# Edge sums of a graph network layer: comparing targets straight from PSUM, and marking the first of equal targets with a weight column

**Profile.** One profiled execution on the slowest core, in us unless ns is written; L12 is line 12 of the kernel. 1 busy time (PEld: TensorE's weight loads), 2 busy tenths in 40 slices (PEclk: granted clock), 3 DMA queues, 4 the chain that ended last, 5 costly groups with the idle time before them and its releaser, 6 DMA issues.

```text
span 1629.2 us, 37042 instructions
## 1 busy us (share of the span) xinstructions
PE 1592.4 (98%) x8289; PEld 1363.3 (84%) x8289; DVE 1462.3 (90%) x4870; ACT 1295.9 (80%) x2152; POOL 992.9 (61%) x549
## 2 busy tenths in 40 slices
PE   8999999999999999999999999999999999999994
PEld 7899888888888888888888888888888888888883
DVE  8799689999998999999899999989999988888986
ACT  3255788888888888888888888888888888888883
POOL 5337888888888888788888878888888200000000
PEclk9599999999999999999999999999999999999997
DMA  6754334545445454444545444454544323223222
GB/s 241 280 178 95 63 51 90 97 97 93 94 94 97 89 95 97 92 93 95 97 89 96 97 92 93 96 96 90 96 98 90 89 87 88 81 85 90 83 65 67
DMA packets 263536, 162.74 MB, mean 100 GB/s; under 512 B 172883, under 2 KB 230722, under 8 KB 263502
## 3 DMA queue, kind: packets, MB, share of 16 engines
q1 hardware_dynamic: 97102, 151.84, 32.1%
q0 software_dynamic: 166400, 10.51, 12.7%
HBM read 81.23 MB, written 80.19 MB: 99 GB/s over the span
## 4 chain that ended last, share of the span: by engine, by line
PE 95%; DVE 3%; DMA 1%; issue 0%; ACT 0%; SPq 0%; DVEq 0%; ACTq 0%
PE bank L619 11%; PE bank L620 11%; PE bank L621 11%; PE bank L604 6%; PE bank L578 6%; PE bank L582 6%; PE bank L580 6%; PE bank L581 6%; PE bank L579 6%; PE bank L606 6%; PE bank L605 5%; PE bank L631 5%; PE bank L513 5%; PE bank L591 4%; PE bank L492 3%; DVE h L788 2%
## 5 line engine op out<-in xcount | busy, mean ns | idle before, releaser
L459 POOL DMA_INDIRECT node_sums<-sums_out,rows_out x400 | 903.2, 2258 | 211.3 <-issue 204.4
L719 ACT ACTIVATE h<-bank,b_col 128x500 f32<-128x500 f32 x400 | 270.8, 677 | 196.0 <-PE bank L621 196.0
L1000 DVE TENSOR_TENSOR h_lo<-h,h_hi 128x500 fp32r<-128x500 f32 x400 | 270.3, 678 | 125.5 <-ACT h_hi L724 122.6
L620 PE MATMUL bank<-h_lo,w_hi 128*128 128x500 f32 x800 | 311.2, 389 | 0.0
L621 PE MATMUL bank<-h_hi,w_lo 128*128 128x500 f32 x800 | 311.2, 389 | 0.0
L619 PE MATMUL bank<-h_hi,w_hi 128*128 128x500 f32 x800 | 311.0, 389 | 0.0
L724 ACT ACTIVATE h_hi<-h 128x500 fp32r<-128x500 f32 x400 | 249.1, 623 | 16.2
L950 DVE TENSOR_SCALAR out_rows<-y_rows,mean,rstd 125x128 f32<-125x128 f32 x800 | 255.5, 374 | 1.1 <-DMA out<-out_rows 1.0
L692 ACT ACTIVATE h<-bank,b_col 128x500 f32<-128x500 f32 x400 | 247.6, 673 | 2.6 <-PE bank L582 1.8
L978 DVE TENSOR_TENSOR h_lo<-h,h_hi 128x1000 fp32r<-128x1000 f32 x200 | 240.1, 1200 | 10.1 <-ACT h_hi L709 9.7
L709 ACT ACTIVATE h_hi<-h 128x1000 fp32r<-128x1000 f32 x200 | 208.2, 1041 | 0.0
(11 more groups left out here) (105 smaller groups left out, 2942.4 us busy)
## 6 DMA issues: line engine op xcount, KB each, us to landing
x_in<-xT SPq DMA_DIRECT2D x200, 250.0 KB, 4.8
out<-out_rows SPq DMA_DIRECT2D x200, 250.0 KB
node_sums<-out_rows SPq DMA_DIRECT2D x30, 625.0 KB, 8.0
agg_in<-node_sums SPq DMA_DIRECT2D x200, 93.8 KB
edges<-edge_rows SPq DMA_DIRECT2D x50, 187.5 KB
node_sums<-sums_out,rows_out POOLq DMA_INDIRECT x400, 4.8
yT<-target_rows SPq DMA_DIRECT2D x2, 195.3 KB
w_raw<-W SPq DMA_DIRECT2D x1, 256.0 KB, 4.5
```

What stands on the lines that cost most here:

```text
L459: nc.gpsimd.indirect_dma_start(table, bass.IndirectOffsetOnAxis(ap=rows_out[:, b, u:u + 1], axis=0), sums_out[:, b, u, :], None, bounds_ch ...
L620: nc.tensor.matmul(o, w2_hi[:, t, cols], h1_lo[:, d, t, :], start=False, stop=False)
L719: nc.scalar.activation(h2[:, m, :], l2_ps[m][:, 0:GROUP], ACT.Silu, bias=b2_col[:, m:m + 1]).then_inc(h2_ready, 1)
L1000: nc.vector.tensor_tensor(h2_lo[:, d, m, :], h2[:, m, :], h2_hi[:, d, m, :].bitcast(F32), ALU.subtract).then_inc(h2_lo_ready, 1)
```

**Timings so far.**

| what | before |
|---|---|
| time, median of 3 runs | 1720.69 us (1635.42, 1720.69, 1721.39) |
| span of the profiled execution | 1629.2 us |
| busy share of the span: PE, DVE, ACT, POOL | 98%, 90%, 80%, 61% |
| mean granted TensorE clock | 0.982 |
| PE in the chain that ended last | 95% |
| last sums of the edge stage end, first matmul of the node stage (L591) starts | 173.73 us, 174.91 us |
| GpSimd idle before the first copy of sums (L441) | 50.3 us |
| node_sums writes of zeros | x30, 625.0 KB each |
| edges<-edge_rows loads | x50, 187.5 KB each |

**Task.**

```python
dst = jnp.minimum((100000 * uniform(50000) ** 2.0).astype(int32), 99999)   # then sorted
agg_edge = segment_sum(edge_attr_48, dst, num_segments=100000)             # (100000, 48)
collected = concatenate([x, agg_edge], axis=1)                             # (100000, 176)
h = silu(collected @ W1 + b1)          # 256
h = silu(h @ W2 + b2)                  # 256
delta = h @ W3 + b3                    # 128
out = layernorm(x + (x + delta), axis=-1)
```

**Patch.**

- VectorE compares half a chunk (4 tiles, 500 columns) in one instruction, straight from PSUM and without the mask; ScalarE's copy of the targets is gone.
- The edge rows get a 49th column, which ScalarE fills for each chunk with a weight that is a power of two and falls with the partition. The summing matmul gives its sum over equal targets; this sum is compared with 2.5 times the edge's own weight, and an edge whose sum is larger goes to a spare row.
- ScalarE makes the selecting matrix of each chunk (`select_chunk`), which VectorE did before.
- TensorE does each spreading matmul once; the repeats are gone.
- The 30 writes of zeros are issued 3 to every four loads of edges instead of 5.
- The set-up parts lie over 22 chunks instead of 14, and the first 16 tiles come in another order.

```diff
-ZERO_PER_FOUR = 5
-CHUNK_PARTS = {2: (0, 1), 3: (2, 3), 4: (), 5: (), 6: (4,), 7: (5,), 8: (6,), 9: (7,), 10: (8,), 11: (9,),
-               12: (), 13: (10, 11), 14: (), 15: (12, 13)}
-PART_CHUNKS = len(CHUNK_PARTS)
-RANGES_CHUNK, REACH_CHUNK, NEED_CHUNK = 4, 11, 13
+ZERO_PER_FOUR = 3
+FIRST_ORDER = (0, 3, 6, 1, 4, 7, 2, 5, 8, 11, 14, 9, 12, 15, 10, 13)
+EDGE_COLS = EDGE_DIM + 1
+HALF = CHUNK // 2
+CHUNK_PARTS = {2: (0,), 3: (1,), 4: (2,), 5: (3,), 7: (4,), 8: (5,), 12: (6,), 13: (7,), 14: (8,), 15: (9,),
+               18: (10, 11), 21: (12, 13)}
+PART_CHUNKS = 22
+RANGES_CHUNK, REACH_CHUNK, NEED_CHUNK = 5, 16, 19
+TOP_EXP = 127 + 62
...
-        edges = sb("edges", [EDGE_TILE, tiles, EDGE_DIM])
+        edges = sb("edges", [128, tiles, EDGE_COLS])
...
-            nc.gpsimd.memset(lower[:], 1.0).then_inc(lower_made, 1)
+            nc.gpsimd.iota(first_exp[:], [[0, 1]], base=TOP_EXP, channel_multiplier=-1,
+                           allow_small_or_imprecise_dtypes=True).then_inc(firsts_made, 1)
...
+            pool.wait_ge(firsts_made, 1)
+            nc.gpsimd.tensor_scalar(first_bits[:], first_exp[:], float(1 << 23), None, ALU.mult).then_inc(firsts_made, 1)
...
+            pool.wait_ge(firsts_made, 2)
+            nc.gpsimd.tensor_scalar(first_over[:], first_bits[:].bitcast(F32), 2.5, None, ALU.mult).then_inc(firsts_made, 1)
...
-            def spread_targets(c, b, times=3):
-                pe.wait_ge(selected, c + 1)
+            def spread_half(c, b, n):
+                if n == 0:
+                    pe.wait_ge(selected, c + 1)
+                half = slice(n * HALF * EDGE_TILE, (n + 1) * HALF * EDGE_TILE)
+                nc.tensor.matmul(t_row_ps[2 * b + n][0:EDGE_TILE, 0:HALF * EDGE_TILE], select[:, b, :],
+                                 target_parts[:, half], start=True, stop=True).then_inc(spread, 1)
+            def spread_next(c, b):
                 for n in range(2):
-                    if not isinstance(c, int) or c > 1:
-                        pe.wait_ge(t_row_ready, 2 * c + n - 3)
-                    half = slice(n * (CHUNK // 2) * EDGE_TILE, (n + 1) * (CHUNK // 2) * EDGE_TILE)
-                    for _ in range(times if n == 0 else 1):
-                        last = nc.tensor.matmul(t_row_ps[2 * b + n][0:EDGE_TILE, 0:CHUNK // 2 * EDGE_TILE],
-                                                select[:, b, :], target_parts[:, half], start=True, stop=True)
-                    last.then_inc(spread, 1)
+                    pe.wait_ge(matched, 2 * c + n + 1)
+                    spread_half(c + 2, b, n)
...
-            def sum_chunk(c, b, k=None):
-                if isinstance(c, int):
-                    pe.wait_ge(edges_landed[c % 4], 16 * (c // 4 + 1))
-                else:
-                    pe.wait_ge(edges_landed[k], 4 * (c - k) + 16)
+            def sum_chunk(c, b):
+                pe.wait_ge(matched, 2 * c + 2)
+                pe.wait_ge(firsts_set, c + 1)
                 if not isinstance(c, int) or c > 1:
                     pe.wait_ge(sums_stored, c - 1)
                 for u in range(CHUNK):
-                    if u % 2 == 0:
-                        pe.wait_ge(matched, c * CHUNK + u + 2)
-                    last = nc.tensor.matmul(sums_ps[b][0:EDGE_TILE, u * EDGE_DIM:(u + 1) * EDGE_DIM],
+                    last = nc.tensor.matmul(sums_ps[b][0:EDGE_TILE, u * EDGE_COLS:(u + 1) * EDGE_COLS],
                                             match[b][:, u, :],
-                                            edges[:, bass.ds(c * CHUNK, CHUNK), :][:, u, :],
+                                            edges[0:EDGE_TILE, bass.ds(c * CHUNK, CHUNK), :][:, u, :],
                                             start=True, stop=True)
                 last.then_inc(summed, 1)
...
-            for c in range(2, 2 + PART_CHUNKS):
-                spread_targets(c + 2, c % 2, times=4)
+            for c in range(2):
+                for n in range(2):
+                    spread_half(c, c, n)
+            for c in range(2 + PART_CHUNKS):
+                spread_next(c, c % 2)
                 sum_chunk(c, c % 2)
...
                 for k in range(4):
-                    spread_targets(4 * i + k + 2, k % 2)
-                    sum_chunk(4 * i + k, k % 2, k)
+                    spread_next(4 * i + k, k % 2)
+                    sum_chunk(4 * i + k, k % 2)
+            sum_chunk(chunks - 2, 0)
+            sum_chunk(chunks - 1, 1)
             pe.wait_ge(dve_setup, NEEDS_READY)
-            keep_awake(3)
-            sum_chunk(chunks - 2, 0)
-            keep_awake(3)
-            sum_chunk(chunks - 1, 1)
-            keep_awake(5)
+            keep_awake(8)
...
-            def copy_targets(c, b):
-                for n in range(2):
-                    act.wait_ge(spread, 2 * c + n + 1)
-                    if not isinstance(c, int) or c > 1:
-                        act.wait_ge(matched, (c - 2) * CHUNK + 4 * n + 4)
-                    nc.scalar.activation(
-                        t_row[:, b, 4 * n:4 * n + 4, :].rearrange("p u e -> p (u e)"),
-                        t_row_ps[2 * b + n][0:EDGE_TILE, 0:4 * EDGE_TILE], ACT.Copy).then_inc(t_row_ready, 1)
+            def set_firsts(c, k):
+                act.wait_ge(edges_landed[k], 4 * (c - k) + 16)
+                nc.scalar.activation(edges[0:EDGE_TILE, bass.ds(c * CHUNK, CHUNK), EDGE_DIM],
+                                     first_bits[:].bitcast(F32).to_broadcast([EDGE_TILE, CHUNK]), ACT.Copy)\
+                    .then_inc(firsts_set, 1)
+            def select_chunk(c, b):
+                if not isinstance(c, int) or c > 1:
+                    act.wait_ge(spread, 2 * c - 2)
+                nc.scalar.activation(select[:, b, :], pick[:, bass.ds(c, 1)].to_broadcast([128, EDGE_TILE]),
+                                     ACT.Copy).then_inc(selected, 1)
             def store_sums(c, b):
                 act.wait_ge(summed, c + 1)
                 nc.scalar.activation(
-                    edges[:, bass.ds(c * CHUNK, CHUNK), :].rearrange("p u c -> p (u c)"),
-                    sums_ps[b][0:EDGE_TILE, 0:CHUNK * EDGE_DIM], ACT.Copy).then_inc(sums_stored, 1)
+                    edges[0:EDGE_TILE, bass.ds(c * CHUNK, CHUNK), :].rearrange("p u c -> p (u c)"),
+                    sums_ps[b][0:EDGE_TILE, 0:CHUNK * EDGE_COLS], ACT.Copy).then_inc(sums_stored, 1)
...
             with act.Fori(1, chunks // 4) as i:
                 for k in range(4):
-                    copy_targets(4 * i + k + 2, k % 2)
+                    set_firsts(4 * i + k + 2, (k + 2) % 4)
+                    select_chunk(4 * i + k + 3, 1 - k % 2)
                     store_sums(4 * i + k, k % 2)
...
             def choose_spare(c, b):
-                dve.wait_ge(matched, (c + 1) * CHUNK)
+                dve.wait_ge(sums_stored, c + 1)
                 if not isinstance(c, int) or c > 1:
                     dve.wait_ge(rows_ready, c - 1)
-                nc.vector.scalar_tensor_tensor(go_spare[:, b, :], n_match[:, b, :], 1.5,
-                                               to_spare[:, bass.ds(c * CHUNK, CHUNK)],
+                nc.vector.scalar_tensor_tensor(go_spare[:, b, :], edges[0:EDGE_TILE, bass.ds(c * CHUNK, CHUNK), EDGE_DIM],
+                                               first_over[:], to_spare[:, bass.ds(c * CHUNK, CHUNK)],
                                                ALU.is_gt, ALU.mult).then_inc(spare_chosen, 1)
...
-            def match_chunk(c, b, more=True, parts=()):
-                first = isinstance(c, int) and c == 0
-                if not isinstance(c, int) or c > 1:
+            def match_half(c, b, n):
+                dve.wait_ge(spread, 2 * c + n + 1)
+                nc.vector.tensor_tensor(
+                    match[b][:, n * HALF:(n + 1) * HALF, :],
+                    t_row_ps[2 * b + n][0:EDGE_TILE, 0:HALF * EDGE_TILE].rearrange("p (u e) -> p u e", u=HALF),
+                    t_col[:, bass.ds(c * CHUNK, CHUNK)][:, n * HALF:(n + 1) * HALF]
+                    .rearrange("p (u o) -> p u o", o=1).to_broadcast([EDGE_TILE, HALF, EDGE_TILE]),
+                    ALU.is_equal).then_inc(matched, 1)
+            def match_chunk(c, b, parts=()):
+                later = not isinstance(c, int)
+                if later or c > 1:
                     dve.wait_ge(summed, c - 1)
-                    dve.wait_ge(spare_chosen, c - 1)
-                for u in range(CHUNK):
-                    if u % 4 == 0:
-                        dve.wait_ge(t_row_ready, 2 * c + u // 4 + 1)
-                    nc.vector.scalar_tensor_tensor(match[b][:, u, :], t_row[:, b, u, :],
-                                                   t_col[:, bass.ds(c * CHUNK, CHUNK)][:, u:u + 1], lower[:], ALU.is_equal,
-                                                   ALU.mult, accum_out=n_match[:, b, u:u + 1]).then_inc(matched, 1)
-                    if first and u == 0:
-                        select_chunk(2, 0)
-                    if u == 3 and more:
```

(117 more changed lines are left out.)

**Estimate beforehand.** TensorE was to bound the edge stage at about 2.15 us a chunk, VectorE just below and DMA next; ending near 138 instead of 174 us, it saves 36 us: 1635 us less 36 us, forecast 1600 us, range 1575 to 1688 us.

**Effect.** The kernel now needs 1.8% more time.

The changed kernel took 1658.6 us (four runs, 1657.67 to 1659.34). The kernel before has shorter runs, which on the two later chips too lie between 1623 and 1636 us, and longer ones of 1720.7 to 1722.9 us (three of its first four), and every ratio here is taken against the shorter ones. So taken, the changed kernel is slower by 1.75%: the ratio is 1.0175, with an interval of 1.0135 to 1.0214. The forecast was 1600 us and faster.

What follows compares the result with a forecast made beforehand.

Steps and rivals of the forecast that it cites:

- From the edge stage to the total: Node stage follows the edge stage's last sums (173.73 us) and keeps TensorE busy, so edge-stage savings come off the total.
- The costs at full clock: Edge stage, per chunk: TensorE falls from 2.65 to about 2.15 us; VectorE stays just below, 729 ns bounding each 500-column compare.
- DMA as the next limit: Edge stage: about 28.6 MB of zeros and edges at 269 GB/s take 106 us, some 2.3 us a chunk.
- 14 us allowed for a shorter spell of half clock: Edge stage: 14 us added for a shorter spell at half clock, since the set-up is spread out.
- the 138 us forecast: Edge stage end: 50 chunks in 108 to 115 us, begun near 8 us, plus 14 us for the clock.
- The base of 1635 us: Shorter time of the kernel before, from which the forecast took off 36 us.
- the strongest way to the other side: Edge stage: thinner matmul stream waits, TensorE stays at 1.2 GHz; 50 chunks at 4.3 us end at 223 us, total near 1680 us.
- Slower by over 2%: Whole kernel: outcome of a time more than 2% above the kernel before, chance 0.10.
- within 2%: Whole kernel: outcome of a time within 2% of the kernel before, chance 0.28.
- The stated range: Whole kernel: 1575 to 1688 us, the upper part being for runs of the longer kind (1721 - 36).

**Why the prediction was wrong.**

**The main cause.** Taking out the repeated matmuls left TensorE with a thin stream, in each chunk two spreading matmuls of 500 columns and sixteen short summing passes. Once its clock had fallen to 1.2 GHz, near 43 us, it did not come back before the node stage, though TensorE was busy all the time. A chunk of the edge stage then took 4.19 us instead of the 2.20 us it took before the fall. This is shown by one edit: with 24 wide matmuls of no use put in at 71 us and nothing else changed, the clock was back at 2.4 GHz by 75 us, the chunks took 2.20 us again, and the kernel took 1607.1 us instead of 1658.6 us. With the repeats alone put back the clock did not fall in the steady part, and the kernel took 1610.7 us. With the repeats alone taken out of the kernel before, that kernel took 1691.8 us.

**From the edge stage to the total: right in the main.** The forecast said that the node stage follows the last sums on TensorE and keeps it busy to the end, so that what the edge stage loses or gains goes onto or off the total. The node stage started 23.6 us later (198.55 against 174.91 us), and the span grew by 28.3 us. Of the 4.7 us left, about half is the first groups of nodes at 1.2 GHz until about 204 us, where before they started at full clock. In the run with the burst they started at full clock too, and its node stage was still 2.5 us longer than before (1456.8 against 1454.3 us); where these 2.5 us come from is open.

**The costs at full clock: right, but not beside GpSimd's flags.** Forecast were 2.15 us a chunk on TensorE and at most 729 ns for a half-chunk compare. Measured: 2.20 us and 675 ns. In the run with the burst VectorE stayed below TensorE: it sat idle for 18 of 56 us at full clock. From 31 to 44 us it did not: while GpSimd made its flags the chain of waits runs through VectorE, which was busy for 9.7 of 10 us.

**DMA as the next limit: wrong, without weight.** The forecast took 269 GB/s from the old profile as what DMA can give, and so 106 us for edges and zeros, 2.3 us a chunk. That row had a DMA share of 0.72, so it showed no ceiling. The changed kernel moved 306 to 308 GB/s over the first 100 us, at a share of 0.95 to 0.98, and GpSimd's first copy of sums started at 95.72 us instead of 105.23 us. No wait of TensorE for edges shows in its trace, and with the flags held back TensorE did a chunk every 2.20 us from 10 to 116 us without a gap.

**The step that failed: 14 us allowed for a shorter spell of half clock.** It rested on the mean clock of 0.74 between 50 and 100 us before, and on the set-up being spread out. It treated the recovery at 76 us as something that comes by itself. Windows of the kernel before:

```profile
...
56.00:76.00 20.00, 20.00 (x76) 18.05 (x77) 12.56 (x87) 5.70 (x12) 0.00 (x0) 0.50 0.69 259
...
76.00:77.00 1.00, 1.00 (x10) 1.00 (x9) 1.00 (x9) 0.53 (x2) 0.00 (x0) 0.81 1.05 397
...
```

There TensorE was already busy without a gap from 56 us on, at half clock, with five wide spreading matmuls in each chunk (2.2 of 5.45 us), and the change takes three of the five away. Measured in the changed kernel: 36 of the 50 chunks ran at half clock, 33 of them at 4.19 instead of 2.20 us and the last three, with no spreading between them, in 9.95 us instead of 5.04 us (3 x 1.68). That is 65.7 + 4.9 = 71 us instead of 14. It moves the end of the last sums from the 138 us forecast to the 195.09 us measured, and the forecast of 1600 us to 1657 us; 1658.6 us were measured. That the sum then closes within 2 us is in part luck. The base of 1635 us was about 4 us above the profiled run of before (its span is 1629.2 us, and in the changed kernel a time is 1.7 us longer than its span). Against that, the eight filler matmuls behind the last sums, which write to a bank that nobody reads, took 3.46 us where before five took 1.18 us, and the node stage took 4.7 us more.

The forecast had named a stay at 1.2 GHz as the strongest way to the other side and priced it at 1680 us, with all 50 chunks slow at 4.3 us. That was the right mechanism in the main. The clock fell after 14 chunks and not from the start, and it stayed low without the waits that the forecast gave as the reason. "Slower by over 2%" had a chance of 0.10 and "within 2%", where 1.75% lies, one of 0.28. The stated range holds 1658.6 us only by its upper part, which was meant for runs of the longer kind. The rows that bear on the mechanism, five wide matmuls a chunk while the clock was low and two left by the change, were in the profile of before.

**Why the clock fell near 43 us: the block of work is shown, its way of acting is argued.** From 29 to 43 us GpSimd makes the conflict flags (which tiles overlap in their targets with one of the three before them) on one partition. During its operation of 3.25 us a VectorE operation that has a median of 157 ns took 1.69 us, the compare behind it came late, TensorE waited 0.98 us, and by 44 us the clock was at half. With this block held back until 44 chunks were summed, TensorE kept 2.4 GHz for 106 us of the same thin stream, and the kernel took 1614.4 us; one of eight runs took 1690.8 us, with no trace of it. So the block in that place brings the fall. That it does so by TensorE's wait fits the traces, but no run changed the wait alone. The later fall of that run, near 122 us behind a wait of 1.79 us, does not settle it, for there the clock falls without a wait too (see the last section). Nor is GpSimd needed: in the kernel before without its repeats the clock fell between 10 and 20 us, with GpSimd idle and TensorE busy for 9.79 of 10 us.

The Trainium skill, in "GPSIMD Engine Reference", section "Specifications", says that GpSimd's SBUF interfaces are shared with VectorE, with contention for VectorE instructions that have two SBUF inputs. The trace agrees: the delayed operation reads two SBUF tensors, and the compare, which reads one operand from PSUM, took 0.67 us in the same stretch as elsewhere.

**The busy share did not tell the clock.** The Trainium skill, in "TensorE: Matmul & The Clock Gate", section "What's actually happening", says that the clock gate follows how busy TensorE has been. Taken as the profile's busy share, this case disagrees: 145 us at 100% busy, from 50 to 195 us, at a granted clock of 0.50.

**With the clock up, the change does pay.** With the burst in it the changed kernel took 1.2% less than the kernel before, and with the repeats put back 1.1% less. With the repeats TensorE spreads as much as before, at 2.65 us a steady chunk as before, yet the last sums ended at 149.25 us instead of 173.73 us, since TensorE waited less and the clock did not fall. Which part of the change gives this, the compare, the order of the set-up or the fewer writes of zeros, was not separated. A version with the flags out of the way, the scatters not late and a burst in reserve was not tried.

**What to carry to other kernels.**

Before taking matmuls that nobody reads out of a kernel, look at the granted clock beside the busy time: where it is 0.5 at 100% busy and then rises, ask which matmuls ran while it rose, and whether the change leaves them. Where nothing in the stage is known to lift it again, price a fall of the clock as the whole rest of the stage at half speed, not as a spell. A small operation of an engine with slack may be the trigger, so look for calls far above their own median next to a long GpSimd operation; here a short burst of wide matmuls behind that place, 7.3 us of work, took 51 us off the time.

**What was not expected of the hardware.**

- The clock can fall with no wait at all. The last three chunks have no spreading between them, and there the clock fell while TensorE was busy without a gap, in the run with the burst (143 us) and in the one with the repeats put back (147 us). Windows of the run with the repeats put back, where only summing passes ran from 143.25 us:

```profile
...
145.00:147.00 2.00, 2.00 (x21) 2.00 (x20) 1.61 (x5) 0.78 (x2) 0.30 (x1) 1.00 0.18 11
147.00:148.00 1.00, 1.00 (x10) 1.00 (x8) 0.39 (x2) 0.22 (x1) 1.00 (x1) 0.71 0.08 16
148.00:149.00 1.00, 1.00 (x6) 1.00 (x7) 0.00 (x0) 0.00 (x0) 0.70 (x1) 0.50 0.00 0
...
```

- The same stream ran at either clock: the chunks of two spreading matmuls and sixteen summing passes ran for 106 us at 2.4 GHz in the run with the flags held back and for 140 us at 1.2 GHz in the changed kernel.
- One GpSimd operation on a single partition (1 x 1200, 3.25 us) stretched a VectorE operation of 8 columns with two SBUF inputs from 157 ns to 1.51, 1.69 and 2.26 us in three runs. In each of them the VectorE operation ended 0.29 us before the GpSimd one (40.32 and 40.61 us in the changed kernel), whenever it had started: it was held for what was left of the GpSimd operation.
